# Sparse attention with gathered keys: GpSimd waits for each block's landing, and two more query tiles pick their keys by 0/1 products

## What was changed

The list of tiles with 0/1 products grows by tiles 5 and 6. The memsets between the gathers of a block go, and before the first gather of a block GpSimd waits until the block before it has landed. One more buffer for the 0/1 matrices is added, other buffers move to make room (the normalized rows have 2 buffers and not 4), and the scatter of tile t - 7 follows tile t, no longer that of t - 6. Of tiles 0 and 7 to 15 the keys are still gathered: 304 gathers.

```diff
-ONE_HOT = (1, 2, 3, 4)
+ONE_HOT = (1, 2, 3, 4, 5, 6)
-NVS, NOH = 7, 6
+NVS, NOH = 7, 7
-LAG_SCATTER = 6
-SPACE = 64
+LAG_SCATTER = 7
...
-        x1 = sb("x1", [P, 4, D])
+        x1 = sb("x1", [P, 2, D])
...
-                   for i in range(NOH)]
+                   for i in range(NOH - 1)]
+        one_hot += [sb("one_hot_last", [P, CH // 2])[:, :].bitcast(BF16)]
...
-                            if g % GPB:
-                                link(pool.memset(spacer[:, :], 0.0))
+                            if g % GPB == 0 and o > FIXED:
+                                pool.wait_ge(s_g[(o - 1) % RING], gathered(o - 1))
                             pool.indirect_dma_start(
                                 ring[o % RING][:, g % GPB, DR:], None, key_rows,
                                 bass.IndirectOffsetOnAxis(ap=idx[:, t, g:g + 1], axis=0),
...
-                    if t >= 4:
-                        dve.wait_ge(s["x1d"], t - 3)
-                        dve.wait_ge(s["x1_cp"], t - 3)
+                    if t >= 2:
+                        dve.wait_ge(s["x1d"], t - 1)
+                        dve.wait_ge(s["x1_cp"], t - 1)
```

More of the change, by code:

```diff
@@ L294, in program @@
         rank_tab = sb("rank_tab", [P, 2, 2, HALF])
-        spacer = sb("spacer", [P, SPACE])
         raw = sb("raw", [P, HALF + 1])
@@ L370, in program @@
         kmu_flat = kmu[:, :, :].rearrange("p t f -> p (t f)")
+        key_lo = sb("key_lo", [P, parts])
         key_part = [v.bitcast(BF16).rearrange("p (t n) -> p t n", t=KTM) for v in
-                    (kmu_flat[:, 0:parts], kmu_flat[:, parts:2 * parts], zrow[:, 0:parts])]
+                    (kmu_flat[:, 0:parts], zrow[:, 0:parts], key_lo[:, :])]
         rank_t = zrow[:, parts:parts + NSEL]
-        key_rest = zrow[:, parts + NSEL:parts + NSEL + KTM * (DR + CKV)].rearrange("p (t n) -> p t n", t=KTM)
-        idx_half = [zrow[:, 5 * P - NSEL // 2 * (i + 1):5 * P - NSEL // 2 * i].bitcast(F16)
+        key_rest = qt[:, :, :, :].rearrange("p a h f -> p (a h f)")[:, 0:KTM * (DR + CKV)].rearrange(
+            "p (t n) -> p t n", t=KTM)
+        idx_half = [kmu_flat[:, parts + NSEL // 2 * i:parts + NSEL // 2 * (i + 1)].bitcast(F16)
                     for i in range(len(ONE_HOT))]
@@ L831, in x1_transpose @@
                     pe.wait_ge(s["x1_n"], t + 1)
-                    pe.transpose(PX, x1[:, t % 4, :], ident).then_inc(s["x1_t"], 1)
+                    pe.transpose(PX, x1[:, t % 2, :], ident).then_inc(s["x1_t"], 1)
                 def router(t):
@@ L1052, in x1_copy @@
                     act.wait_ge(s["x1_n"], t + 1)
-                    act.activation(xr[:, t, :], x1[:, t % 4, :], ACT.Copy, scale=2.0).then_inc(s["x1d"], 1)
+                    act.activation(xr[:, t, :], x1[:, t % 2, :], ACT.Copy, scale=2.0).then_inc(s["x1d"], 1)
                     act.wait_ge(s["x1_t"], t + 1)
@@ L1332, in normalize @@
                     dve.wait_ge(s["ln_a"], 2 * t + 2)
-                    if t >= 4:
-                        dve.wait_ge(s["x1d"], t - 3)
-                        dve.wait_ge(s["x1_cp"], t - 3)
-                    dve.tensor_scalar(x1[:, t % 4, :], xa[:, :], mv[:, 0, 0:1], lnv[:, 1, 0:1], ALU.subtract,
+                    if t >= 2:
+                        dve.wait_ge(s["x1d"], t - 1)
+                        dve.wait_ge(s["x1_cp"], t - 1)
+                    dve.tensor_scalar(x1[:, t % 2, :], xa[:, :], mv[:, 0, 0:1], lnv[:, 1, 0:1], ALU.subtract,
                                       ALU.mult).then_inc(s["x1_n"], 1)
```

## The computation

```python
c_kv = x @ W_dkv
I = einsum('bths,h->bts', relu(einsum('bthd,bsd->bths', q_i, k_i)), idx_w)
_, idx = top_k(where(causal, -inf, where(local, inf, I)), 96)
key_c   = (c_kv @ W_uk)[bi, idx]
value   = (c_kv @ W_uv)[bi, idx]
key_r   = pope(x @ W_kr)[bi, idx], angles by rank among the 96
attn = softmax((q_c . key_c + q_r . key_r) * scale)
x = layernorm(x + (attn . value) @ W_out)
# then: top-1 of 32 experts, a gated sum of shifted rows, top-2 of 8 experts
```

## Baseline

| | before |
|---|---|
| median of 3 runs | 942.32 us (941.16 to 943.76) |
| profiled execution | 941.24 us |
| its span | 939.2 us |
| TensorE busy | 838.2 us (89%) |
| VectorE busy | 679.0 us (72%) |
| ScalarE busy | 508.3 us (54%) |
| GpSimd busy | 492.5 us (52%) |
| gathers of keys issued | 368 (284 + 48 + 36 by ring region) |
| VectorE busy, 429.8 to 465.8 us | 32.0 of 36.0 us |
| TensorE busy, granted clock, 361.5 to 394.5 us | 32.4 of 33.0 us, 1.00 |
| TensorE busy, granted clock, 620 to 668 us | 42.7 of 48.0 us, 0.64 |

### Its profile

One profiled execution on the slowest core, in us unless ns is written; L12 is line 12 of the kernel. 1 busy time (PEld: TensorE's weight loads), 2 busy tenths in 40 slices (PEclk: granted clock), 3 DMA queues, 4 the chain that ended last, 5 costly groups with the idle time before them and its releaser, 6 DMA issues.

```text
span 939.2 us, 17728 instructions
## 1 busy us (share of the span) xinstructions
PE 838.2 (89%) x5742; PEld 491.0 (52%) x5742; DVE 679.0 (72%) x1979; ACT 508.3 (54%) x1463; POOL 492.5 (52%) x738
## 2 busy tenths in 40 slices
PE   6877999999999999999999979878989986979784
PEld 3334556565655565656565645445559433535352
DVE  2879899888698898999899976412222389586863
ACT  5455766554567878787787744434422243334130
POOL 4610048878857777777777777777300624211200
PEclk8768999999999999999999985867598998979797
DMA  8300122122101101101111111090025100000000
GB/s 250 68 22 1 36 45 57 47 55 50 32 20 26 29 24 28 26 24 28 28 29 24 29 27 25 24 253 24 20 86 158 53 7 0 1 12 0 12 12 12
DMA packets 59642, 39.98 MB, mean 43 GB/s; under 512 B 27072, under 2 KB 51360, under 8 KB 59424
## 3 DMA queue, kind: packets, MB, share of 16 engines
q1 hardware_dynamic: 44064, 23.40, 9.6%
q0 software_dynamic: 12800, 14.15, 6.1%
q10 hardware_dynamic: 2688, 1.31, 0.5%
HBM read 33.31 MB, written 5.55 MB: 41 GB/s over the span
## 4 chain that ended last, share of the span: by engine, by line
PE 53%; POOL 15%; DVE 10%; issue 10%; ACT 7%; DMA 2%; SPq 0%; POOLq 0%; DVEq 0%; ACTq 0%
POOL G L621 9%; PE psI L655 6%; PE psK L745 6%; PE psS L1753 3%; PE psK L641 3%; PE psP L807 3%; ACT R L903 3%; PE psS L781 2%; PE psP L814 2%; PE psP L796 2%; PE psS L784 2%; POOL spacer L620 2%; DVE G L1971 2%; POOL w_first L621 2%; PE psM L718 2%
## 5 line engine op out<-in xcount | busy, mean ns | idle before, releaser
L621 POOL DMA_INDIRECT G<-key_rows,idx x284 | 284.7, 1003 | 182.6 <-DVEq L1142 83.2
L655 PE MATMUL psI<-kiT,qiT 64*128 64x512 f32 (+5 forms) x320 | 90.9, 590 | 16.5 <-ACT R L903 16.2
L999 ACT ACTIVATE PR<-PR,rinv 128x208 f32<-128x208 f32 x128 | 58.8, 460 | 75.2 <-DVE rinv L1319 75.0
L641 PE MATMUL psK<-cst 128*128 128x512 bf16 x315 | 93.5, 408 | 4.9 <-ACT KT L1007 4.9
L1031 ACT ACTIVATE PT<-psP 128x256 f32<-128x256 f32 x128 | 48.4, 378 | 87.5 <-PE psP L814 85.6
L1115 DVE SCALAR_TENSOR_TENSOR SC<-R,w_i,SC 128x512 f32<-128x512 f32 (+5 forms) x120 | 78.4, 653 | 4.3 <-ACT R L903 1.4
L1145 DVE MAX8 top<-SC 128x8 f32<-128x128 f32 (+15 forms) x64 | 78.4, 1226 | 2.3
L903 ACT ACTIVATE R<-psI 128x512 f32<-128x512 f32 (+5 forms) x160 | 73.3, 510 | 10.7 <-PE psI L655 9.2
L1147 DVE FIND_INDEX8 idxf<-top,SC 128x8 uint32<-128x128 f32 (+15 forms) x64 | 78.2, 1222 | 0.0
L1259 DVE TENSOR_TENSOR G<-G,rank_tab 128x256 f32<-128x256 f32 x75 | 31.0, 414 | 59.0 <-DMA G<-key_rows,idx 58.9
L1548 POOL TENSOR_SCALAR rstd<-mv 128x4 f32<-128x4 f32 x12 | 3.1, 258 | 129.3 <-DVE mv L1944 129.3
(11 more groups left out here) (348 smaller groups left out, 1891.9 us busy)
## 6 DMA issues: line engine op xcount, KB each, us to landing
G<-key_rows,idx POOLq DMA_INDIRECT x284, 2.4
rtmp<-idx_rows SPq DMA_DIRECT2D x32, 128.0 KB, 3.1
xslots<-zrow SPq DMA_DIRECT2D x4, 320.0 KB, 9.2
SC<-xslots SPq DMA_DIRECT2D x8, 160.0 KB, 2.3
yslots<-SC ACTq DMA_DIRECT2D x8, 160.0 KB, 2.8
V<-val_rows SPq DMA_DIRECT2D x15, 80.0 KB
xr<-in_x SPq DMA_DIRECT2D x1, 1024.0 KB, 9.4
qiT<-in_w_gate SPq DMA_DIRECT2D x4, 256.0 KB, 4.6
```

Of the source, the lines that this page charges most:

```text
L621: pool.indirect_dma_start(ring[o % RING][:, g % GPB, DR:], None, key_rows, bass.IndirectOffsetOnAxis(ap=idx[:, t, g:g + 1], axis=0),).then ...
L641: pe.matmul(ps[:, :].rearrange("p (a n) -> p a n", a=2), warm_w, warm_x, start=True, stop=True, skip_group_check=True)
L655: pe.matmul(psI[i][:, 0:w], lhs, kiT[64 * i:64 * i + 64, CH * c:CH * c + w], start=True, stop=True).then_inc(s["i_mm"], 1)
```

## A guess before measuring

GpSimd's gathers were taken to bound the first layer: tile 9's indices at 332 us plus 7 x 51.7 = 694 us at worst, 668 at best, likeliest 683, 20 us later than now; kernel 962 us, between 936 and 982.

## Measured

The kernel now needs 10.3% more time.

The changed kernel takes 1039.40 us (median of 9 runs, 1037.87 to 1040.88), the kernel before 941.88 us (10 runs): a ratio of 1.103, with a 95% interval from 1.102 to 1.105. It is 97.5 us slower.

A forecast was written before the change was run, and what follows sets the result against it.

The forecast's parts named there:

- the direction: Whole kernel: slower than before, 962 us, with a chance of 0.73 for slower.
- the bounding engine: First layer: GpSimd's issue of gathers sets its end, through a chain of waits from about 470 us to 661 us.
- GpSimd's last gather ends the first layer: End of the first layer: it ends when GpSimd's last gather lands, likeliest at 683 us, 20 us later than now.
- The price of a block: GpSimd's gathers, per block: 6.3 us without fills and with the wait, against 5.68 us with fills.
- the last term: Price of a block: about 0.25 us added after the last gather's landing of 2.33 us.
- The indices of tile 9: Index work ahead of tile 9's gathers: indices some 10 to 20 us later, about 332 us.
- The sum for the added products: Tiles 5 and 6: 96 products at 0.67 us on TensorE and 0.375 us on VectorE, about 36 us each.
- Tile 8's indices: Index work ahead of tile 8's gathers: indices may come some 20 us sooner.
- the prediction's worst case: Last landing of the first layer: tile 9's indices at 332 us plus 7 x 51.7 = 694 us.
- the 64 gathers which go leave GpSimd idle earlier: GpSimd, gathers removed: they only leave it idle earlier, since it waited for indices there anyway.
- The way to the other side: Gathers overlap landings, 5.4 us a block, early indices of tiles 8 and 9: 925 us; faster by over 0.3%: 0.2.

## Afterwards

### Why the prediction was wrong

The prediction had the direction and the bounding engine right and the size wrong by a factor of five: 962 us, in a range up to 982 us, against 1039.4 us measured.

The main cause of the measured outcome is the wait for each block's landing. The kernel before with that wait alone in place of the fills took 1038.3 us, 96 us slower; the changed kernel with that wait alone taken out took 945.4 us, 94 us faster than with it. With the fills (the memsets between the gathers of a block) put back in place of the wait, the changed kernel took 974.8 us, 65 us faster. Every block then holds a landing that nothing overlaps: 2.35 us from the last gather's start to its data, and 0.73 us more until the next gather starts, in a stream of gathers that sets the end of the first layer.

- That GpSimd's last gather ends the first layer, and that it would come later: right. It moved from 662.45 to 762.35 us, and what follows it stayed at 277 us.
- The price of a block, put at 3 x 1.24 + 2.33 + 0.25 = 6.3 us: the last term was mis-sized. Ahead of the result no row read from the trace showed how long GpSimd takes to start again after a wait for a landing; 0.25 us was assumed, 0.73 us it is. That is 3.8 us a tile. Nor had the sum a term for landings that come late: two took 5.73 and 4.75 us while the expert weights were loaded, and gathers of 1.2 us stand among those of 0.94 us. For the kernel before the same sum gives 8 x 5.68 + 1.3 = 46.7 us a tile, where a tile took 48.3 us, so it fell short already there. A tile was put at 51.7 us and cost 56.6 us, 34 us over seven tiles.
- The indices of tile 9, put some 10 to 20 us later than before, at about 332 us in the worst case: this step failed too. They came 53.8 us later than before and released GpSimd at 366.45 us, 34 us behind that worst case. The sum for the added products was wrong to begin with: 96 products at 0.67 us are 64 us on TensorE, not the 36 us stated, which is VectorE's share (96 x 0.375 us). The chain of the changed kernel bears out the 0.67 us (4.66 us for 7 products). Nor was this load carried into the time at which the indices come: the plan hands out index work by steps, and each step of tile 6 grew to about 7 us. Tile 8's indices, put 20 us sooner, came 6 us sooner. With a third of the products the first gather of tile 9 came at 337.49 us. These two errors, 34 us each, put on the 694 us of the prediction's worst case, give the 762 us measured.
- That the 64 gathers which go leave GpSimd idle earlier: right in kind, GpSimd sits for 40 us ahead of tile 9. With the fills put back in the changed kernel, so with the products as the main difference from the kernel before, it took 974.8 us, 32 us slower than that kernel.
- The way to the other side, 925 us with unfilled gathers at 5.4 us a block: it was told of the kernel with the wait in it, where it did not happen. Without wait and fills gathers do come at 1.25 us, 5.0 us a block, and still the kernel took 945.4 us: the indices of tile 9 came as late as in the change, and the chain of work that ended last went through TensorE and VectorE, with no gather of a key in it from 40 to 700 us.

The two costs do not add: the wait alone costs 96 us, the products with the smaller edits of the change 32 us, both together 97.5 us. What the smaller edits cost by themselves was not measured. With the wait alone GpSimd never waits for indices again after tile 5 at 127.85 us, and pays the dear tile eleven times (57.1 us each, against 47.9 us). With the products it is last held up at tile 9 and pays seven times. As long as the gathers set the end, it is the last forced stop plus the tiles that remain times their price; a cost ahead of a later stop is not paid.

The granted clock was 1.00 (2.4 GHz) from 150 to 550 us in the changed kernel, where TensorE was busy 47 to 50 of every 50 us. Between 600 and 750 us it was 0.57 to 0.66 on the mean, so between the two levels and nearer the lower one, 1.2 GHz, in a stretch where TensorE was busy 37 to 40 of 50 us and the chain ran through gathers. With the wait taken out it was 0.83 and 1.00 in the two stretches from 600 to 700 us. That the clock follows the wait and adds nothing of its own is argued from this and not shown: no run kept one without the other.

### What to carry to other kernels

A wait for a DMA's landing in the loop that issues the DMAs puts the whole latency, and the start behind it, into the period of the loop; where the consumers wait on the same semaphores anyway, it bought no time here. In a stream that is bound by its own issue, look for the last point at which something else holds it, and count the price only from there on; a change that takes work away ahead of that point gains nothing, and one that moves the point back loses what it moves (the last gather came 38 us later for a stop moved by 40 us). And look for what sets the end next: here cheaper gathers gained nothing once TensorE and VectorE set it. If work is planned by steps, a longer step delays all that the plan put into it, on whichever engine that runs.

### What the runs showed of the hardware

Indirect gathers of 128 rows can be issued back to back at 1.25 us (0.94 us of work and 0.30 us between). With neither wait nor fills 160 of them, those of tiles 9 to 13, ran with no wait but a scatter after each tile; over tiles 9 to 15 a tile cost 42.7 us, against 32 x 1.25 + 1.3 = 41.3 us for 32 such gathers and a scatter. GpSimd's instruction of 0.94 us is over before the data is there, in the changed kernel's chain mostly at 2.25 to 2.5 us after its start; the Trainium skill says in "Perfetto Trace Analysis", section "DMA Instruction — SWDGE (GPSIMD)", that the profiler's end of such an instruction is the end of writing descriptors and not of moving data, and the trace agrees. After a wait for a landing the next gather started 0.73 us later, more than twice the 0.30 us between two gathers that wait for nothing.
